# Second layer of a two-layer transformer kernel: GpSimd's bias addition ordered behind the inverse deviations, and the last output group's second half in another PSUM bank

### Which function is being tuned?

```python
def reference(x, ...):
    xn = _layernorm(x)
    x = x + _L0_attn_ref(xn, ...) + _L0_ffn_ref(xn, ...)
    xn = _layernorm(x)
    x = x + _L1_attn_ref(xn, ...) + _L1_ffn_ref(xn, ...)
    return x

def _L1_attn_ref(x, Wq, bq, Wk, bk, Wv, bv, Wo, bo, beta):
    ...
    q = jax.nn.softmax(be * q, axis=-1)
    k = jax.nn.softmax(be * k, axis=-1)
    kv = jnp.cumsum(jnp.einsum('zsD,zsd->zsDd', k, v), axis=1)
    kn = jnp.cumsum(k, axis=1)
    num = jnp.einsum('zsD,zsDd->zsd', q, kv)
    den = jnp.sum(q * kn, axis=-1, keepdims=True)
    out = num / den
    ...
    return out @ Wo.T + bo

def _L1_ffn_ref(x, w_gate, w_up, w_down):
    ...
    h = jax.nn.silu(gate) * up
    return jnp.einsum('bsh,dh->bsd', h, wd)
```

### What was edited?

GpSimd waits, before it adds the output bias of batch b, for all steps of that batch's layer norm (`ln_step`), where it waited only for the projection's addition. The second half of the last output group gathers in bank 2, which holds the values' product of the second layer (`V_BANK`), and waits for the readers of the last values (`kv_ready`) and no longer for the addition of the group before (`x_added`). All else, the work of each instruction too, stays.

```diff
--- before.py
+++ after.py
@@ -346,7 +346,7 @@
 
         def y_bank(part):
 
-            return ONES_BANK if part == slice(0, TPC // 2) else Y_BANK
+            return Y_BANK if part == slice(0, TPC) else ONES_BANK if part.start == 0 else V_BANK
 
         def is_last(b):
             return isinstance(b, int) and b == B - 1
@@ -741,6 +741,7 @@
             def bias_x1(b):
 
                 pool.wait_ge(proj_added, 2 * b + 2)
+                pool.wait_ge(ln_step, LN_STEPS * (b + 1))
                 for n in range(2):
                     nc.gpsimd.tensor_tensor(xres[:, ds(bt * b + TPC * n, TPC), :], x1[:, TPC * n:TPC * n + TPC, :],
                                             bo_b[:, 1, :].unsqueeze(1).broadcast_to([P, TPC, D]),
@@ -1133,7 +1134,7 @@
                 dve.wait_ge(v1_done, c + 1)
                 dve.wait_ge(sig_ready, 4 * c + 4)
                 for dst, k in ((kv, s_k), (kvn, s_kn)):
-                    nc.vector.scalar_tensor_tensor(out=dst[:, tc, :], in0=ps[:, 2, :], scalar=bv1c,
+                    nc.vector.scalar_tensor_tensor(out=dst[:, tc, :], in0=ps[:, V_BANK, :], scalar=bv1c,
                                                    in1=k[:, tc, :], op0=ALU.add, op1=ALU.mult
                                                    ).then_inc(kv_ready, 1)
 
@@ -1475,7 +1476,7 @@
 
             def value(b, tc):
                 wait(pe, kv_ready, 2 * (2 * b + tc))
-                nc.tensor.matmul(ps[:, 2, :], wT[:, W_V1, :], xnT1(b, tc), start=True, stop=True).then_inc(v1_done, 1)
+                nc.tensor.matmul(ps[:, V_BANK, :], wT[:, W_V1, :], xnT1(b, tc), start=True, stop=True).then_inc(v1_done, 1)
 
             def pair_sums(b, tc):
 
@@ -1501,6 +1502,8 @@
                     bank = y_bank(part)
                     if bank == ONES_BANK:
                         pe.wait_ge(scans, 3 * (c + 1))
+                    elif bank == V_BANK:
+                        pe.wait_ge(kv_ready, 2 * (c + 1))
                     else:
                         wait(pe, x_added[1], c)
                     for n in tiles:
@@ -1573,7 +1576,7 @@
 ROOT_STEPS = 1 + 3 * NEWTON
 LN_STEPS = 2 * TPC + 1 + ROOT_STEPS + 1
 GU_BANKS, GU_SLOTS = (3, 2), (2, 4)
-DEN_BANK, ONES_BANK, Y_BANK = 1, 7, LAST_CTX
+DEN_BANK, V_BANK, ONES_BANK, Y_BANK = 1, 2, 7, LAST_CTX
 QK_BANKS = (4, 5, 6, 4)
 
 _INS = ['L0_attn_hidden_states', 'weights', 'int_weights', 'vectors', 'output_biases']
```

### What did one profiled run look like?

The page is one execution under the profiler, slowest core; times in us unless marked ns, Lnnn a source line. Parts: engine busy times, 40 slices in busy tenths (PEclk is TensorE's granted clock), DMA queues, the critical chain, the costliest instruction groups (busy, mean ns, idle before and its releaser), DMA issues.

```text
span 821.1 us, 17852 instructions
## 1 busy us (share of the span) xinstructions
PE 804.5 (98%) x7076; PEld 278.8 (34%) x7076; DVE 750.8 (91%) x913; ACT 685.0 (83%) x1258; POOL 188.4 (23%) x197
## 2 busy tenths in 40 slices
PE   8999999999999999999999999999999999999998
PEld 6553442222222222222222222222222223365565
DVE  7959989999999999999999999999999974699986
ACT  3764369999999999999999999999999988867762
POOL 3655540000000010011001000100110011297676
PEclk9999999999999999999999999999999999999999
DMA  4264231212221241313123130403232021111000
GB/s 145 55 146 105 56 76 26 51 25 54 53 65 38 43 100 23 69 43 75 26 54 85 31 76 18 102 2 76 53 65 43 12 75 32 43 39 52 26 26 27
DMA packets 38028, 45.43 MB, mean 55 GB/s; under 512 B 14580, under 2 KB 27124, under 8 KB 36408
## 3 DMA queue, kind: packets, MB, share of 16 engines
q1 hardware_dynamic: 36792, 42.25, 22.4%
q10 hardware_dynamic: 1152, 2.04, 0.8%
HBM read 26.15 MB, written 13.63 MB: 48 GB/s over the span
## 4 chain that ended last, share of the span: by engine, by line
PE 74%; DVE 17%; ACT 4%; POOL 2%; issue 1%; DMA 1%; POOLq 0%; SPq 0%; DVEq 0%; ACTq 0%
PE ps L1408 29%; PE ps L1391 26%; DVE negmax L1036 12%; PE ps L1236 7%; PE ps L1368 4%; PE ps L1248 3%; POOL arena L668 1%; PE ps L1508 1%; ACT probs L902 1%; POOL arena L728 1%; DVE probs L982 1%; PE ps L1333 1%; DVE stats L967 1%; PE ps L1225 1%; PE ps L1478 1%
## 5 line engine op out<-in xcount | busy, mean ns | idle before, releaser
L1036 DVE TENSOR_REDUCE negmax<-ps 128x1 f32<-128x1024 f32 x512 | 585.3, 1212 | 26.8 <-PE ps L1368 26.7
L902 ACT ACTIVATE probs<-ps 128x512 f32<-128x512 f32 x1024 | 548.9, 596 | 33.4 <-PE ps L1391 12.3
L1408 PE MATMUL ps<-probs,v_st 128*32 128x256 f32 x4096 | 327.0, 391 | 3.9 <-ACT probs L902 3.7
L1391 PE MATMUL ps<-qb,kb 50*128 50x512 bf16 x1024 | 311.8, 381 | 0.2
L1368 PE MATMUL ps<-ka,qa 48*128 48x512 bf16 x980 | 301.0, 381 | 0.4
L1408 PEld LDWEIGHTS ps<-probs,v_st 128*32 128x32 f32 x4096 | 80.7, 108 | 216.3 <-ACT probs L902 203.4
L1391 PEld LDWEIGHTS ps<-qb,kb 50*128 50x128 bf16 x1024 | 64.8, 93 | 213.5 <-ACT probs L902 192.0
L379 POOL CAST nm_parts<-nm_turned 128x32 bf16<-128x32 f32 x30 | 6.9, 228 | 474.6 <-DVE nm_turned L1045 474.6
L1236 PE MATMUL ps<-xnT,wT 128*128 128x512 f32 x192 | 93.5, 613 | 1.6 <-ACT arena L812 0.9
L1368 PEld LDWEIGHTS ps<-ka,qa 48*128 48x128 bf16 x980 | 58.9, 93 | 23.8 <-issue 16.3
L1236 PEld LDWEIGHTS ps<-xnT,wT 128*128 128x128 f32 x192 | 32.8, 189 | 43.9 <-issue 25.8
(11 more groups left out here) (113 smaller groups left out, 488.2 us busy)
## 6 DMA issues: line engine op xcount, KB each, us to landing
qa<-q_near SPq DMA_DIRECT2D x16, 256.0 KB, 4.1
qb<-q_near SPq DMA_DIRECT2D x16, 256.0 KB, 4.3
v_st<-arena SPq DMA_DIRECT2D x16, 256.0 KB, 4.0
qb<-nm_parts SPq DMA_DIRECT2D x256, 1.0 KB, 1.7
c_scr<-ctx_raw SPq DMA_DIRECT2D x16, 256.0 KB, 2.0
xres<-_attn_hidden_states_dram SPq DMA_DIRECT2D x8, 256.0 KB, 8.2
qa<-q_far SPq DMA_DIRECT2D x16, 128.0 KB, 4.2
qb<-q_far SPq DMA_DIRECT2D x16, 128.0 KB, 4.4
```

The source lines that it names most:

```text
L902: nc.scalar.activation(probs[:, g % 2, k, :], ps[:, b_bank(g, k), :], ACT.Exp).then_inc(exp_done, 1)
L1036: nc.vector.tensor_reduce(negmax[:, par, h // (HPG // 2), h % (HPG // 2), tt:tt + 1], ps[:, lo:hi + 1, :], AX.XY, ALU.max, negate=True).th ...
L1391: nc.tensor.matmul(ps[:, b_bank(g, k), :], kb[rows, par, kt * P:(kt + 1) * P], qb[rows, par, 4 * slot + k, :], start=True, stop=True).then ...
L1408: last = nc.tensor.matmul(ps[32 * q:32 * q + 32, ctx_bank[u], cols], v_st[:, par, kt, slot, :], probs[:, g % 2, q, cols], start=(u_g == 0 ...
```

### How long did it take before?

| | |
|---|---|
| time, median of 3 runs | 822.96 us (822.64 to 822.96) |
| the profiled execution | 822.88 us, span 821.1 us |
| busy: PE, DVE, ACT, POOL | 98%, 91%, 83%, 23% of the span |
| chain that ended last | PE 74%, DVE 17%, ACT 4%, POOL 2% |
| L745 (`bias_x1`), 8 of them | 1.27 us each |

### What happened to the run time?

New time over old: 0.9970, so close to no change.

The changed kernel takes 820.26 us (median of 8 runs, 820.17 to 820.57) where the kernel before takes 822.76 us beside it (8 runs): 2.5 us less, a ratio of 0.9970 (95% interval 0.9959 to 0.9981). The profiled span fell from 821.1 to 818.5 us. TensorE's granted clock is 9 tenths or more of full speed in all 40 slices of both pages, and its mean is 1.000 in both.

What follows compares the result with a forecast made beforehand. It took hand-offs between TensorE, ScalarE, VectorE and GpSimd in the last seventh of the span, and the very end, as bounding; 1.0 us (second batch) + 1.2 us (end) = 2.2 us, giving 820.8 us, between 819.6 and 822.0.

Steps and rivals of the forecast that it cites:

- The additions stood in VectorE's way: Second batch: VectorE's 128x8 operations at L1113 and L946 take 2.04 and 1.20 us beside GpSimd's bias additions, other steps 0.17.
- VectorE gets up to 1.9 + 1.0 us back: Second batch, L1113 and L946: with the additions behind the inverse deviations, VectorE regains up to 1.9 + 1.0 us.
- Of TensorE's 1.55 us ScalarE lets 1.0 through: Second batch: TensorE can use only its idle 1.55 us, and ScalarE limits the gain to roughly 1.0 us.
- The forecast named the fourth gate product: Second batch: ScalarE, its first silu (L790) idling just 0.16 us, holds this product to roughly 1.0 us earlier.
- In the later batch nothing there waits for VectorE: Later batch: L1113 took 0.53 us and nothing there waits for VectorE, so no gain was counted.
- The end is worth 1.2 us: Kernel end: 24 down matmuls run together in 2.84 us; attention products start near 815.9 instead of 817.09, saving 1.2 us.
- The way to a slower kernel: First two batches: additions beside L1124's normalisations (2.14 us) could cost TensorE 2.5 us each, ending at 825.8; slack should hold.
- the case that had a chance of 0.76: Whole kernel: faster by over 0.2%, chance 0.76; against within 0.2% at 0.20 and slower at 0.04.

### Why the forecast of 820.8 us was right in its main mechanism and 0.5 us too high

**The main cause of the 2.5 us.** Two waits of TensorE for VectorE went away, and they are worth about the same: 1.55 us of idle in the second batch, for products that came late because GpSimd's bias additions stretched two small VectorE operations before them, and 0.95 us of idle near the end, for a PSUM bank that VectorE's addition had to free first. With the new order of GpSimd's bias additions alone the kernel took 821.47 us, 1.3 less than before; with the new bank of the last half alone it took 821.59 us, 1.2 less; the two add up to the 2.5 us of the whole change.

**The additions stood in VectorE's way: right.** The forecast was that two 128x8 operations of the layer norm took 2.04 and 1.20 us only because GpSimd's additions (1.27 us each) ran beside them. With the additions cut to one column at their old place the operations took 0.79 and 0.17 us and the kernel 821.50 us, as with the additions moved. In the Trainium skill, "SBUF — State Buffer", section "Who interferes with whom", VectorE and GpSimd share one port pair as an exclusive lock: a VectorE operation in a two-port mode (`tensor_scalar` can enter one), or one with two inputs in SBUF beside a GpSimd operation that reads SBUF, contends for it; whichever starts first holds it for the whole instruction, and the other waits. The traces agree: the 128x8 `tensor_scalar` from SBUF to SBUF (L1113) took 0.53, 1.00 or 2.04 us beside GpSimd and 0.17 without it, while VectorE's products, with one of their tensors in PSUM, took 1.41 us for two both with the additions beside them and without.

**VectorE gets up to 1.9 + 1.0 us back: a little too much.** It got 2.3 us (its products start at 738.42 and not at 740.76). The first operation fell only to 0.80 us, since another GpSimd instruction, the last normalisation of the first layer's context (2.35 us, to 736.3), still ran when it came. The size did not matter for the time, since ScalarE held TensorE back further on.

**Of TensorE's 1.55 us ScalarE lets 1.0 through: right.** TensorE's pair sums started 1.9 us earlier (1.8 without the 0.08 us by which the two profiles stood apart already), more than the 1.55 us of idle, and the gate product behind them 1.1; 1.0 was left at the start of the third batch. After the change TensorE waits 0.56 us for ScalarE's silu behind its eight normalisations; with half of those left out the wait was gone and the kernel took 819.45 us, 0.8 less than the changed one. The forecast named the fourth gate product as the one held back; it is the third of the gate and up products, which the first silu's buffer lets go, by the same mechanism and in nearly the same size.

**"In the later batch nothing there waits for VectorE": wrong, by 0.3 us.** The forecast put the gain in the third batch at 0. In the third batch TensorE was late twice by little before the change (1.03 us and not 0.89 from the attention products to the value product, 3.81 and not 3.59 from the last gates to the second pair sums). In TensorE's matmul rows neither gap carries a releaser; only the weight load of the first shows 0.2 us of wait for VectorE's products. The first one ScalarE takes back (its own wait grew from 0.29 to 0.56 us); the second one counts. There VectorE's reciprocal ended at 782.03 us, and the pair sums that overwrite what it reads could have started at 781.96. After the change VectorE begins the products of that batch at 765.64 and not at 768.32, and both gaps are closed. With the third batch's bias additions cut to one column, and those of the fourth left at their old place, both were closed too (0.89 and 3.59 us). TensorE stood 1.10 us earlier at the start of the third batch and 1.39 us earlier behind those pair sums. The step that failed was to look for VectorE's effect only where its own operations are long, and not at the waits further on that the same lateness reaches.

**The end is worth 1.2 us: right.** The forecast was that the second half's down matmuls, in a bank that is free already, follow the first half's at once. The last attention products start 2.71 us after the first half's down matmuls, where it was 3.91. The 24 rows of matmuls take 2.87 us in one run, where 2.84 was forecast. VectorE's last division ended at 813.6, before the down matmuls did, so TensorE's own work sets the pace there now.

**The way to a slower kernel: it was there, and the slack held it.** The forecast feared that the additions at their new place slow VectorE's normalisations of the first two batches, up to 825.8 us if TensorE waited for these. They do run beside them: the eight normalisations take 4.11 us and not 2.14 in the first batch and 4.10 in the second. In the first they end at 687.29 us and are wanted at 689.43; in the second VectorE is idle for 3.08 us before its next products. With the new order alone the kernel took 821.47 us, with the third batch's additions cut short 821.50: no cost of the new place shows.

The sum: forecast 1.0 + 1.2 = 2.2 us; measured 1.0 to 1.1 in the second batch, 0.3 in the third, 1.2 at the end, 2.5 us. The gain was thus 0.3 us larger than forecast; the other 0.2 us of the 0.5 is the starting point, 822.96 us in the first three runs of the kernel before and 822.76 in the eight beside the changed one. The measured 820.26 us lies inside the range of 819.6 to 822.0, and it is faster by 0.30%, the case that had a chance of 0.76.

### What carries over to other kernels?

When a tiny VectorE operation takes many times its usual length, look at what GpSimd runs in the same moments, and move the GpSimd work to a place where VectorE reads from PSUM or idles; what it is worth is set by the idle time of the engine that waits for VectorE, less what the next engine in line holds back (here 2.3 us on VectorE became 1.1 us on TensorE). Then follow an engine's lateness beyond its own long operations: a gap of 0.2 us between matmul groups, which no row of TensorE's gives a releaser for and which the start-to-start distances of the two traces show, was 0.3 us with the restart behind it. At the end of a kernel, work that needs no late result but waits for a buffer to come free (12 rows of matmuls behind one addition) is worth a free buffer of its own, here 1.2 us.

### What did the runs show of the hardware that was not expected?

A VectorE operation that waits for GpSimd need not get its turn when the GpSimd instruction ends that ran when it came. Before the change the 128x8 `tensor_scalar` began at 735.56, while GpSimd's context normalisation ran until 736.3; GpSimd's next instruction began at 736.30, and the VectorE operation ended only at 737.60, when the first of the two additions (736.30, 1.26 us, to 737.56) was over. The next VectorE operation then waited for the second addition (1.20 us, to 738.83). After the change, with nothing behind the context normalisation, the same operation ended at 736.28, 0.80 us after it began. So a queue of GpSimd instructions can cost a VectorE operation more than one of them. It doesn't always: with the additions cut to one column, which began at 736.10, the same operation ended at 736.16, as the context normalisation did (736.14). What decides the turn stays open; no run here was made for it.
